# One pass of a language-model tower on one core: logs ahead of the exponents, score rows by quads, attends between transposes

**Trace summary.** How to read it: one execution, slowest core, us unless ns; L and a number is a source line. 1 busy time by engine, 2 the same in 40 slices (tenths; PEclk the granted TensorE clock), 3 DMA queues, 4 the chain that set the end, 5 groups by cost and what they waited for, 6 DMA issues and landing times.

```text
span 494.5 us, 10045 instructions
## 1 busy us (share of the span) xinstructions
PE 444.5 (90%) x3223; PEld 368.5 (75%) x3223; DVE 403.2 (82%) x1505; ACT 344.2 (70%) x829; POOL 128.5 (26%) x151
## 2 busy tenths in 40 slices
PE   0979375696999999999999999999999999999984
PEld 0868154586888888888888888888888888888841
DVE  6543412679799999999999999999999999999863
ACT  4223999955777777777777777777777777777710
POOL 3002200003333333333333333333333333332211
PEclk9987555567999999999999999999999999999996
DMA  7543603031344444544444444444444444441111
GB/s 282 221 147 113 266 0 111 1 112 42 135 166 164 161 166 161 176 160 171 169 165 162 156 157 154 155 156 155 154 156 167 165 156 154 156 155 45 48 38 42
DMA packets 15751, 69.47 MB, mean 140 GB/s; under 512 B 1732, under 2 KB 1764, under 8 KB 11604
## 3 DMA queue, kind: packets, MB, share of 16 engines
q0 software_dynamic: 7168, 52.43, 30.7%
q1 hardware_dynamic: 8532, 16.41, 9.2%
HBM read 58.29 MB, written 10.54 MB: 139 GB/s over the span
## 4 chain that ended last, share of the span: by engine, by line
issue 51%; POOL 22%; PE 10%; ACT 9%; DVE 6%; DMA 1%; POOLq 0%; SPq 0%; DVEq 0%; ACTq 0%
POOL wq L312 8%; POOL wq L280 6%; POOL rows L275 6%; PE av L668 4%; POOL rstd L307 3%; ACT L381 3%; ACT L326 2%; ACT rows L381 2%; PE ring L721 2%; PE tl L782 1%; PE av L757 1%; DVE rows L555 1%; ACT lcount L326 1%; DMA tbl<-table 1%; DVE oh L412 1%
## 5 line engine op out<-in xcount | busy, mean ns | idle before, releaser
L757 PEld LDWEIGHTS av<-v_blk,WT 128*128 128x128 f32 x1408 | 209.0, 201 | 26.8 <-ACT WT L371 11.4
L555 DVE CUSTOM_DVE_ANT_0 rows<-rows,lcount,neg_one 128x168 f32<-128x168 f32 x512 | 203.8, 444 | 23.5 <-ACT rows L381 15.7
L757 PE MATMUL av<-v_blk,WT 128*128 128x66 f32 (+1 forms) x1408 | 207.6, 270 | 4.4 <-ACT WT L371 3.2
L381 ACT ACTIVATE rows<-rows,nb 128x168 f32<-128x168 f32 x512 | 188.1, 429 | 25.1 <-DVE nb L555 22.9
L782 PE MATMUL tl<-packed,parts 128*128 128x512 f16 x640 | 187.4, 387 | 1.4 <-DVE parts L620 1.4
L371 ACT COPY WT<-ring 128x512 f32<-128x512 f32 x192 | 101.8, 530 | 66.4 <-PE ring L735 66.2
L735 PE MATMUL ring<-ident,rows 128*128 128x128 f32 x672 | 111.3, 285 | 13.1 <-ACT rows L381 13.1
L735 PEld LDWEIGHTS ring<-ident,rows 128*128 128x128 f32 x672 | 86.4, 150 | 31.1 <-ACT rows L381 17.1
L782 PEld LDWEIGHTS tl<-packed,parts 128*128 128x128 f16 x640 | 71.1, 123 | 29.1 <-issue 2.2
L307 POOL TENSOR_TENSOR rstd<-vs,neg_half 128x1 f32<-128x1 f32 x32 | 18.2, 569 | 203.8 <-DVE vs L607 203.8
L275 POOL DMA_INDIRECT rows<-score_rows,ids_col x32 | 34.1, 1066 | 132.3 <-PE ring L735 104.2
(11 more groups left out here) (102 smaller groups left out, 259.9 us busy)
## 6 DMA issues: line engine op xcount, KB each, us to landing
out<-wv SPq DMA_DIRECT2D x32, 256.0 KB, 2.0
score_rows<-by_id SPq DMA_DIRECT2D x4, 441.0 KB
wk<-wk_t SPq DMA_DIRECT2D x1, 1024.0 KB, 6.2
wq<-wq_t SPq DMA_DIRECT2D x1, 1024.0 KB, 8.6
wv<-wv_t SPq DMA_DIRECT2D x1, 1024.0 KB, 10.7
wp<-wp_t SPq DMA_DIRECT2D x1, 1024.0 KB, 12.9
wf<-wf_t SPq DMA_DIRECT2D x1, 1024.0 KB, 14.7
rows<-score_rows,ids_col POOLq DMA_INDIRECT x32, 6.7
```

What stands on the lines that cost most here:

```text
L381: ex = nc.scalar.activation(w, w, ACT.Exp, bias=nb[:, n % 4, a:a + 1], scale=-1.0)
L555: mx = nc.vector.tensor_tensor_reduce(w, w, lcount[:, t // TPB, t % TPB, :], neg_one[:, 0:1], BIG, ALU.add, ALU.min, nb[:, n % 4, a:a + 1])
L757: mm = nc.tensor.matmul(av[b][:, at:at + V1 * (1 + two)], WT[:, m % NWT, step, :], v_blk[:, k // UB, k % UB, :, :].rearrange("p s d -> p ( ...
```

**Starting point.**

| what | before |
|---|---|
| time, median of 3 runs (492.59 to 497.17) | 496.43 us |
| profiled execution | 496.22 us |
| its span | 494.5 us |
| busy: TensorE, VectorE, ScalarE, GpSimd | 444.5, 403.2, 344.2, 128.5 us |
| TensorE busy in 240 to 360 us | 119.50 us of 120 |
| transposes (L735) in 180 to 460 us | 488, 21 a tile |
| granted TensorE clock in 20 to 30, 50 to 100, 180 to 360 us | 1.00, 0.50, 1.00 |
| ScalarE busy in 50 to 80 us | 29.61 us of 30 |

**Task.**

```python
h = softmax(table, axis=1)[x]              # x: 4 x 1024 ids of 168 values, table 168 x 512
h = h + attn(layernorm(h), Wq, Wk, Wv, Wp)  # 16 heads of 32, causal
h = h + x_ste(layernorm(h), weight) + bias  # weight rounded to -1, 0, 1 times its mean size

def attn(x, Wq, Wk, Wv, Wp):
    ...
    scores = jnp.einsum('bhqd,bhkd->bhqk', q, k) / sqrt(hd)
    scores = jnp.where(causal, -jnp.inf, scores)
    out = jnp.einsum('bhqk,bhkd->bhqd', softmax(scores), v)
    return out.transpose(0, 2, 1, 3).reshape(B, S, D) @ Wp.T
```

**Modification.** All sixteen pairs of counts are made and logged before the loop, among keys, queries and scores; before, ten of them stood in the loop, one a unit, between the exponents. The scores of four heads (a quad) are stored to a DRAM tensor of their own as soon as they are made, and the rows of tiles 0 and 1 are fetched quad by quad; later tiles take whole rows from `score_rows`, as before. Table probabilities, the bound of the values, the value blocks and the halves of the weights are moved to other units or cut into four pieces. On GpSimd the bias is added to the tile ahead of the reciprocal root, not after it. On TensorE the transposes of a unit no longer stand together at its start: in each step one attend comes first, then one transpose, then the projections. LT, LA, NRING and NWT stay as they were.

```diff
-    B_AT = XL_AT + 1
+    B_AT = ST_AT
     OUT_AT = XL_AT + 3
     SLOTS = NT * UNITS
     END = SLOTS + OUT_AT
     STEPS = UB
     NROW, NRING, NWT = 3, 4, 4
-    COUNTS_EARLY = 6
-    FIX_B, FIX_C = 10, 17
-    WP_AT, TERN_AT = 11, 15
+    FIX_AT = {6: 1, 20: 2, 32: 3, 44: 4, 56: 5, 68: 6, 80: 7}
+    HI_AT, WP_AT, TERN_AT = 7, 9, 16
+    QUAD_TILES = 2
...
-            sp.wait_ge(s_probs, 2)
-            sp.dma_start(probs_dram.rearrange("(c p) n -> p c n", p=TH), probs[:]).then_inc(s_pdram, 16)
             for q in range(QUADS):
                 sp.wait_ge(s_s_act, 2 * q + 2)
                 sp.wait_ge(s_s_dve, 2 * q + 2)
-                sp.dma_start(score_rows[:, QW * q:QW * q + QW].rearrange("(c p) (h t) -> p c h t", p=TH, t=T),
-                             by_id[:, :, HQ * q:HQ * q + HQ, :]).then_inc(s_sdram, 16)
+                sp.dma_start(quad_rows[q].rearrange("(c p) (h t) -> p c h t", p=TH, t=T),
+                             by_id[:, :, HQ * q:HQ * q + HQ, :]).then_inc(s_quad[q], 16)
+            sp.dma_start(score_rows.rearrange("(c p) (h t) -> p c h t", p=TH, t=T), by_id[:]).then_inc(s_sdram, 16)
+            sp.wait_ge(s_probs, 2)
+            sp.dma_start(probs_dram.rearrange("(c p) n -> p c n", p=TH), probs[:]).then_inc(s_pdram, 16)
...
+            def fetch_quad(t, q):
+                nc.gpsimd.indirect_dma_start(
+                    rows[:, t, QW * q:QW * q + QW], None, quad_rows[q][:, :],
+                    bass.IndirectOffsetOnAxis(ids_col[:, t:t + 1].bitcast(U32), 0)).then_inc(s_quad_in[t][q], 16)
+
             pool.wait_ge(s_idcol, 2)
-            pool.wait_ge(s_sdram, 16 * QUADS)
-            fetch_rows(0)
+            for q in range(QUADS):
+                pool.wait_ge(s_quad[q], 16)
+                for t in range(QUAD_TILES):
+                    fetch_quad(t, q)
...
+                if (t := tile_at(n, B_AT)) is not None:
+                    pool.wait_ge(s_h2, t + 1)
+                    wait(pool, s_out, t - 1)
+                    nc.gpsimd.tensor_tensor(h2b[:, t % 2, :], h2[:, t % 2, :], bias_b[:], ALU.add).then_inc(s_h2b, 1)
                 if (t := tile_at(n, ST_AT)) is not None:
                     pool.wait_ge(s_vs, t + 1)
                     wait(pool, s_xn, t - 1)
                     nc.gpsimd.tensor_tensor(rstd[:, t % 2:t % 2 + 1], vs[:, t % 2:t % 2 + 1], neg_half[:, 0:1],
                                             ALU.pow).then_inc(s_rstd, 1)
-                if (t := tile_at(n, B_AT)) is not None:
-                    pool.wait_ge(s_h2, t + 1)
-                    wait(pool, s_out, t - 1)
-                    nc.gpsimd.tensor_tensor(h2b[:, t % 2, :], h2[:, t % 2, :], bias_b[:], ALU.add).then_inc(s_h2b, 1)
...
-            keep_k(1)
-            keep_scores(0)
-            keep_k(2)
-            keep_scores(1)
-            keep_k(3)
-            keep_scores(2)
-            keep_scores(3)
-            for e in range(4, COUNTS_EARLY):
-                take_log(e)
-            for r in range(2):
+            for g in range(QUADS):
+                if g + 1 < QUADS:
+                    keep_k(g + 1)
+                keep_scores(g)
+                for e in range(6 + 2 * g, 8 + 2 * g if g + 1 < QUADS else 2 * TPB):
+                    take_log(e)
+                if g + 1 < QUADS:
+                    sum_wf(g)
...
-                if COUNTS_EARLY + n < 2 * TPB:
-                    take_log(COUNTS_EARLY + n)
...
-            keys_and_queries(0)
-            keys_and_queries(1)
-            score_quad(0)
-            keys_and_queries(2)
-            score_quad(1)
-            keys_and_queries(3)
-            score_quad(2)
-            score_quad(3)
-            for e in range(4, COUNTS_EARLY):
-                count(e)
+            queries(0)
+            for g in range(QUADS):
+                if g + 1 < QUADS:
+                    keys(g + 1)
+                score_quad(g)
+                if g + 1 < QUADS:
+                    queries(g + 1)
+                for e in range(6 + 2 * g, 8 + 2 * g if g + 1 < QUADS else 2 * TPB):
+                    count(e)
...
-            def transposes(n):
-                m = n - LT
-                t, u = divmod(m, UNITS)
-                pe.wait_ge(s_e, t * UNITS + unit_needs[u] + 1)
-                wait(pe, s_ring_out, m - NRING + 1)
-                if m < 3:
-                    pe.wait_ge(s_vblk, 2 + 3 * (m + 1))
-                for i, k in enumerate(blocks[u]):
-                    mm = nc.tensor.transpose(ring[m % NRING][:, i * P:i * P + P], rows[:, t % NROW, k * P:k * P + P], ident[:])
-                mm.then_inc(s_ring_in, 1)
+            def place_values():
+                pe.wait_ge(s_vt, 4)
+                pe.wait_ge(s_amax, 3)
+                pe.wait_ge(s_ln, 2 * TPB)
+                for k in range(NB):
+                    h0, h1, at = first_head[k], last_head[k], k % 8 * 2 * HD
+                    if h0 // HQ == h1 // HQ:
+                        spans = [(h0, h1 - h0 + 1, at)]
+                    else:
+                        spans = [(h0, 1, at), (h1, 1, at + HD)]
+                    for h, n, to in spans:
+                        mm = nc.tensor.matmul((av[0], av[1], tl[0])[k // 8][:, to:to + n * HD],
+                                              v_t[:, h // HQ, turn_of[k]:turn_of[k] + P],
+                                              ident[:, HD * (h % HQ):HD * (h % HQ) + n * HD], start=True, stop=True,
+                                              skip_group_check=True)
+                    if k % 8 == 7 or k == NB - 1:
+                        mm.then_inc(s_vb_ps, 1)
+
+            def transpose(t, u, step):
+                m = t * UNITS + u
+                if step >= len(blocks[u]):
+                    return
+                if step == 0:
+                    pe.wait_ge(s_e, t * UNITS + unit_needs[u] + 1)
+                    wait(pe, s_ring_out, m - NRING + 1)
+                    if m < NRING:
+                        pe.wait_ge(s_s_act, 2 * QUADS)
+                        pe.wait_ge(s_s_dve, 2 * QUADS)
+                k = blocks[u][step]
+                mm = nc.tensor.transpose(ring[m % NRING][:, step * P:step * P + P], rows[:, t % NROW, k * P:k * P + P], ident[:])
+                if step == len(blocks[u]) - 1:
+                    mm.then_inc(s_ring_in, 1)
...
-                if COUNTS_EARLY + n < 2 * TPB:
-                    count(COUNTS_EARLY + n)
-                if unit_at(n, LT) is not None:
-                    transposes(n)
+                if n == LA:
+                    place_values()
+                    for step in range(STEPS):
+                        transpose(0, 1, step)
                 for step in range(STEPS):
                     if (u := unit_at(n, LA)) is not None:
                         attend(*u, step)
+                    if (u := unit_at(n, LT)) is not None and n != LA:
+                        transpose(*u, step)
                     for at, which in H_AT.items():
                         if (t := tile_at(n, at)) is not None:
```

More of the change, by code:

```diff
@@ L76, in lm_tower_kernel @@
     NROW, NRING, NWT = 3, 4, 4
-    COUNTS_EARLY = 6
-    FIX_B, FIX_C = 10, 17
-    WP_AT, TERN_AT = 11, 15
+    FIX_AT = {6: 1, 20: 2, 32: 3, 44: 4, 56: 5, 68: 6, 80: 7}
+    HI_AT, WP_AT, TERN_AT = 7, 9, 16
+    QUAD_TILES = 2
     score_rows = nc.dram_tensor("score_rows", [T, H * T], F32, kind="Internal").ap()
+    quad_rows = [nc.dram_tensor(f"quad_rows{q}", [T, QW], F32, kind="Internal").ap() for q in range(QUADS)]
     ctx = ExitStack()
@@ L146, in lm_tower_kernel @@
         wp_hi, wp_lo, wneg, wtern = (packed[:, i] for i in range(4))
-        wabs = sb("wabs", [P, 1], F32)
-        wsum = sb("wsum", [P, 1], F32)
+        wabs = sb("wabs", [P, KC], F32)
+        wsum = sb("wsum", [P, KC], F32)
+        wall = sb("wall", [P, 1], F32)
         thr = sb("thr", [P, 4], F32)
@@ L152, in lm_tower_kernel @@
         lcount = sb("lcount", [P, B, TPB, T], F32)
-        lfix = sb("lfix", [P, 2, TPB, T], F32)
+        lfix = sb("lfix", [P, 2, 2, T], F32)
         rows = sb("rows", [P, NROW, H * T], F32)
@@ L186, in lm_tower_kernel @@
         s_s_ps, s_s_act, s_s_dve, s_sdram = sem("s_psum"), sem("s_set_act"), sem("s_set_dve"), sem("s_stored")
+        s_quad = [sem(f"quad_stored{q}") for q in range(QUADS)]
         s_amax, s_gmax, s_kmax, s_up, s_one, s_downs, s_down = (
@@ L193, in lm_tower_kernel @@
         s_rows = [sem(f"rows_in{b}") for b in range(NROW)]
+        s_quad_in = [[sem(f"quad_in{t}_{q}") for q in range(QUADS)] for t in range(QUAD_TILES)]
         s_prow, s_store = [sem("prow_in0"), sem("prow_in1")], [sem("stored0"), sem("stored1")]
@@ L289, in _ @@
                                            P, ABSMAX).then_inc(s_gmax, 1)
-            for t in range(1, NROW):
+            pool.wait_ge(s_sdram, 16)
+            for t in range(QUAD_TILES, NROW):
                 fetch_rows(t)
@@ L295, in _ @@
                 fetch_probs(t)
-            pool.wait_ge(s_wabs, 1)
```

(154 more changed lines are left out.)

**After the run.** Run time went up by 10.2%.

The changed kernel took 545.0 us (median of 4 runs, 543.38 to 546.81), the kernel before 494.61 us beside it: a ratio of 1.1017, 95% interval 1.094 to 1.1094, so it is some 10% slower.

A forecast was written before the change was run, and what follows sets the result against it. Past the first 110 us TensorE was taken to bound the kernel. From 496 us, 30 us came off for the beginning and tail and 75 us were added for waits in the loop: 541 us, range 500 to 580.

The forecast's parts named there:

- TensorE sets the pace of the loop: Past the first 110 us: TensorE busy for 119.5 of 120 us, its transposes making 12.0 us a tile.
- The wait was worked out from the trace before: Steady loop: from a unit's last transpose to the next unit's first attend, 0.95 us in place of 0.11.
- 2.4 us a tile, 75 us in all: Steady loop: waits left after turns or projections fill about half in four of six units, over 31 tiles.
- Transposes set after attends may also hide fewer weight loads.: Steady loop on TensorE: a possible further cost of the new order, given no size.
- Ten logs out of the loop: Beginning: without the logs a unit takes some 2.6 us instead of 4.7, a gain of about 21 us.
- the earlier rows: Beginning: rows fetched by quads bring some 8 us more.
- the forecast of 2.6 us a unit: Beginning: a unit without logs falls back on TensorE at the low clock, instead of 4.7 us.
- The strongest case against: Loop waits shorter than the trace suggests or filled by queued work: about 468 us; faster by over 1% given 0.18.

**Why the prediction was right.**

The prediction was 541 us, range 500 to 580, slower; the kernel took 545.0 us against 494.61. The main cause is the wait for the copy: one transpose set after each attend ends a unit's transposes with its last step, so the next unit's first attend stands 0.95 us behind that transpose instead of 0.11 us, while ScalarE copies. With the transposes put back together at the unit's start, and all else as changed, the kernel took 464.14 us, 81 us less; the new order put alone into the kernel before cost 71 us.

- **TensorE sets the pace of the loop.** Right: with the transposes together it is busy 120.00 of 120 us (240 to 360 us) and a tile takes 11.70 us; with the wait a tile takes 14.36 us in the changed kernel and 14.35 in the kernel before with the order alone, against 12.02 before the change. The granted clock is 1.00 in these stretches.
- **The wait was worked out from the trace before: 0.27 us for the last transpose, 0.04 to the copy, 0.58 of copying, 0.06 to the attend, 0.95 us in all.** Right: 0.95 us from 300.00 to 300.95 and from 314.36 to 315.31 in the trace of the changed kernel. A turn or two projections fill about half of it, as predicted: in the one unit without them the attend comes 0.84 us later than before, in each of four others some 0.4 us later.
- **2.4 us a tile, 75 us in all.** Right within about a tenth: 14.36 - 12.02 = 2.34 us against the kernel before, and 14.36 - 11.70 = 2.66 us against the changed kernel with the transposes together. Of the 81 us between these two, 5.0 lie before the first turn, the transposes of an attended tile (82.51 against 77.51 us), where the same wait stands in the units. Two things were not counted. The first pair of passes after a wait takes 0.24 us (300.95 to 301.19) and not 0.14 (308.07 to 308.21, where nothing waits, with the lag of the attends raised from 4 to 5 units), five times in a tile; and the order itself gains some 0.2 us a tile, as the next point shows.
- **"Transposes set after attends may also hide fewer weight loads."** Wrong: four attends and four transposes, one after the other, took 1.15 us where nothing waited, and 1.28 us in groups. With the lag raised by one unit and the order kept, the kernel took 487.88 us. What it lost against 464.14 was another wait, 29.5 us in sum, of the projections for a cast that stood behind the late copy on ScalarE; without it a tile would take 11.50 us, by working out, against 11.70.
- **Ten logs out of the loop give 21 us, the earlier rows 8 us, 30 us with the tail.** Too high: in the changed kernel the first turn comes 17.1 us earlier and the end is 1.0 us shorter, 18.1 us in all. The earlier rows, a term put down without a working, brought the first attends forward by 3.8 us (57.67 against 61.42 us), because VectorE waits 10.73 us, until 45.18 us, for the third quad of tile 0, when before the whole row had been there at 44.78. The store of all scores (1764 KB) is issued at 30.28 us, just ahead of that fetch; that it delays the fetch was not tried. The units behind gave 13.3 us and not 21: the forecast of 2.6 us a unit was near with the transposes together (2.46 us), but in the changed kernel the wait for the copy stands there too, and a unit takes 3.2 us.
- **Why 541 came so near to 545 is in part luck.** The gain was put 12 us too high (30 for 18.1) and the loss in the loop 7 us too high (75 for 67.7), and the two errors point opposite ways.
- **What the prediction had no term for.** The kernel with the transposes together has a tile of 11.70 us, not 12.02, and between the first turn and the last attend it needs 361.6 us against 372.3. Some 8 to 9 us of that are the shorter tile; the rest lies in the first tiles, where the granted clock differs (0.76 in 120 to 130 us of the kernel before, 0.50 in 95 to 100 us of the other), and was not taken apart. So the 29 us that this kernel gains on the kernel before (464.14 against 493.16) are not the 29 us forecast for logs and rows: between the profiled executions, which lie 35.3 us apart, the beginning gives 22, the loop 10.7 and the end 2.6. The trace gives a reason for the shorter tile. Timeline of the kernel before, with the bias added (L312) beside the shift of an exponent (L555), and ScalarE and TensorE behind it:

```profile
297.77 1.46 DVE L555 CUSTOM_DVE_ANT_0 rows<-rows,lcount,neg_one 128x168 f32<-128x168 f32 x1
297.77 1.26 POOL L312 TENSOR_TENSOR wq<-wv,bias_b 128x512 f32<-128x512 f32 x1
...
299.92 1.09 ACT L381 ACTIVATE rows<-rows,nb 128x168 f32<-128x168 f32 x3 [0.67 <-DVE nb L555]
...
301.38 0.58 ACT L371 COPY WT<-ring 128x512 f32<-128x512 f32 x1
...
301.69 0.27 PE L735 MATMUL ring<-ident,rows 128*128 128x128 f32 x1
...
302.02 0.30 PEld L757 LDWEIGHTS av<-v_blk,WT 128*128 128x128 f32 x2 [0.29 <-ACT WT L371]
```

  of the changed kernel with the transposes together, the same transpose and attend:

```profile
308.80 0.27 PE L768 MATMUL ring<-ident,rows 128*128 128x128 f32 x1
...
308.90 0.31 PE L791 MATMUL av<-v_blk,WT 128*128 128x33 f32 x2
```

  and of the changed kernel, with the bias (L321) beside the statistics:

```profile
311.26 1.34 POOL L321 TENSOR_TENSOR wq<-wv,bias_b 128x512 f32<-128x512 f32 x1 [4.12 <-DVE wv L622]
311.40 0.69 DVE L628 BATCH_NORM_STATS2 st<-wv 128x6 f32<-128x512 f32 x1
```

  The custom operation, which reads two tensors in SBUF, takes 1.46 us beside the bias and 0.38 alone; the statistics, which read one, take 0.69 us beside it, as before (688 and 689 ns in the mean). The Trainium skill, page "SBUF — State Buffer", section "SBUF: two separate sides", says that a VectorE operation with two SBUF inputs and a GpSimd operation that reads SBUF lock each other out of a shared pair of ports. These rows agree: 1.46 us is the bias's 1.26 and part of the operation's own 0.38. Behind the slow operation exponents and copy are late. In the kernel before the attend at 302.02 stands 0.33 us behind the transpose, and its pair of passes takes 0.24 us; with the transposes together it stands 0.10 us behind, and the pair takes 0.15. That makes 0.32 us, the whole difference of the two tiles. That it comes from the bias was read from the trace, and no run put the bias back alone; with the lag raised by one unit the custom operation was slow again, and the tile, less the 1.05 us of its one wait, came to 11.50 us all the same.
- **The strongest case against, 468 us if the waits were short or filled.** The kernel without them takes 464.14 us, near that figure, though 10.7 us of its gain are the loop's and not the beginning's. In the changed kernel nothing already queued filled the waits: TensorE's timeline has no matmul between the transpose at 314.36 us and the attend at 315.31.

**What to carry to other kernels.**

When two streams of work are set alternately on an engine, look at what consumes the last piece of each. Here the consumer's lag was counted in units, and moving a transpose from the start of a unit to its end took the whole unit of slack away without any lag being changed. Add up, from the trace, the handover from last producer to first consumer (here 0.95 us) and the work that lies between; only what is missing is lost. A gain at the beginning comes once, a wait in the loop 32 times.

**What the runs showed of the hardware.**

- VectorE's custom operation of two SBUF tensors, 0.38 us alone, took 1.46 us beside a GpSimd addition of 1.26 us, and the statistics of one tensor 0.69 us in either case. With the lag raised by one unit, the addition fell beside the custom operation once more, and its mean in 180 to 420 us was back at 450 ns, as before (454), against 387 in the changed kernel.
- At a granted clock of 1.00, four attends and four transposes took 1.15 us one after the other and 1.28 us in groups, 0.29 and 0.32 us for one of each; why was not tried. In the changed kernel, behind a wait, the weight load and the first pass of an attend both start at 300.95 us, and the pair of passes takes 0.24 us; where nothing waits, with the lag raised by one unit, a load starts ahead of its pass (308.21 against 308.36 us), and the pair takes 0.14.
- A change of table cost ScalarE 1.28 us: the log behind it started 0.01 us after its end (51.98 + 1.28 = 53.26, and 53.27). The Trainium skill, page "ScalarE: Activation LUTs", section "What ACT_TABLE_LOAD costs", gives about 1283 ns for the load, which agrees, and a drain of about 1380 ns beside it, which this trace does not show.
